# A convolution kernel's factors: one fp32 product against three products of their high and low parts

**Profile.** The page is one execution under the profiler, slowest core; times in us unless marked ns, Lnnn a source line. Parts: engine busy times, 40 slices in busy tenths (PEclk is TensorE's granted clock), DMA queues, the critical chain, the costliest instruction groups (busy, mean ns, idle before and its releaser), DMA issues.

```text
span 193.3 us, 2658 instructions
## 1 busy us (share of the span) xinstructions
PE 188.3 (97%) x937; PEld 157.7 (82%) x937; DVE 125.5 (65%) x163; ACT 90.1 (47%) x143; POOL 69.9 (36%) x111
## 2 busy tenths in 40 slices
PE   7799999999999999999999999999999999999994
PEld 3488887888888888888778888888999999999994
DVE  0699889369976067868006506379989777777743
ACT  2555075444339734334143221766566565565600
POOL 6048830000000377000000000279869867676700
PEclk9999999999999999999999999999999999999999
DMA  6989990000000000000001600045897988888634
GB/s 202 347 295 428 427 416 24 0 0 2 3 2 0 0 2 3 0 0 0 0 2 23 209 0 0 0 120 172 239 330 284 303 265 270 273 267 243 233 119 153
DMA packets 14654, 27.33 MB, mean 141 GB/s; under 512 B 2450, under 2 KB 4914, under 8 KB 13746
## 3 DMA queue, kind: packets, MB, share of 16 engines
q1 hardware_dynamic: 13922, 25.79, 39.0%
q10 hardware_dynamic: 720, 1.38, 2.0%
HBM read 18.69 MB, written 8.47 MB: 141 GB/s over the span
## 4 chain that ended last, share of the span: by engine, by line
PE 95%; DVE 2%; ACT 1%; issue 0%
PE y_ps L539 12%; PE y_ps L540 12%; PE y_ps L541 12%; PE k_ps L604 10%; PE k_ps L606 10%; PE k_ps L605 10%; PE low_ps L533 4%; PE low_ps L534 4%; PE low_ps L535 4%; PE y_ps L546 4%; PE y_ps L555 2%; PE y_ps L563 2%; PE y_ps L559 2%; PE low_ps L512 2%; PE k_ps L593 1%; PE k_ps L541 1%
## 5 line engine op out<-in xcount | busy, mean ns | idle before, releaser
L395 POOL TENSOR_TENSOR t_lo<-w_raw,t_hi 128x512 fp32r<-128x512 f32 x32 | 45.5, 1435 | 61.3 <-ACT t_hi L457 61.3
L741 DVE COPY_PREDICATED low_sel<-lab_mask,low_ps 32x512 f32<-32x512 int32 x32 | 23.3, 730 | 29.4 <-PE low_ps L535 28.4
L604 PE MATMUL k_ps<-xs_hi,t_hi 128*128 128x128 f32 (+3 forms) x130 | 41.6, 320 | 0.2 <-DVE x_all L813 0.2
L606 PE MATMUL k_ps<-xs_lo,t_hi 128*128 128x128 f32 (+3 forms) x130 | 41.7, 321 | 0.0
L605 PE MATMUL k_ps<-xs_hi,t_lo 128*128 128x128 f32 (+3 forms) x130 | 41.6, 320 | 0.0
L539 PE MATMUL y_ps<-x_hi,w_hi 128*128 128x512 f32 x104 | 40.6, 391 | 0.0
L541 PE MATMUL y_ps<-x_lo,w_hi 128*128 128x512 f32 x104 | 40.6, 391 | 0.0
L540 PE MATMUL y_ps<-x_hi,w_lo 128*128 128x512 f32 x104 | 40.6, 390 | 0.0
L753 DVE TENSOR_TENSOR xs_lo<-x_all,xs_hi 128x512 fp32r<-128x512 f32 x32 | 29.9, 938 | 4.7 <-ACT xs_hi L451 4.7
L813 DVE COPY_PREDICATED x_all<-len_mask,k_ps 128x512 f32<-128x512 int32 x31 | 23.2, 750 | 12.2 <-PE k_ps L606 11.9
L451 ACT CAST xs_hi<-x_all 128x512 fp32r<-128x512 f32 x32 | 19.9, 622 | 18.9 <-PE k_ps L606 18.8
(11 more groups left out here) (128 smaller groups left out, 218.7 us busy)
## 6 DMA issues: line engine op xcount, KB each, us to landing
w_raw<-k_pad SPq DMA_DIRECT2D x32, 256.0 KB, 4.3
out<-x_all SPq DMA_DIRECT2D x31, 256.0 KB, 3.6
x_all<-in_xt SPq DMA_DIRECT2D x7, 1024.0 KB, 13.9
w_raw<-in_wt ACTq DMA_DIRECT2D x4, 256.0 KB, 5.3
x_all<-in_xt SPq DMA_DIRECT2D x4, 256.0 KB, 7.4
ab_raw<-in_ab SPq DMA_DIRECT2D x1, 320.0 KB, 3.5
a_raw<-in_a_lab ACTq DMA_DIRECT2D x1, 320.0 KB, 7.2
out<-x_all SPq DMA_DIRECT2D x2, 128.0 KB, 1.7
```

The lines of the kernel that those rows point to most:

```text
L395: g.tensor_tensor(t_lo[:, k % TR, :], t_raw[:, k % RAW, ::-1], f32(t_hi[:, k % TR, :]), ALU.subtract).then_inc(t_lo_done, 1)
L604: mm(o, t_hi[:, u, cols(lag)], xs_hi[:, b, x], start=(lag == 0), stop=False, skip_group_check=True)
L606: return mm(o, t_hi[:, u, cols(lag)], xs_lo[:, b, x], start=False, stop=ends, skip_group_check=True)
L741: v.copy_predicated(low_sel[:], lab_mask[rows, :].unsqueeze(1).to_broadcast([RANK, GH, P]), low_ps[rows, g % 2, :].rearrange("p (h b) -> p ...
```

**Timings so far.**

- Median of 3 runs: 196.37 us (195.5 to 196.44)
- The profiled execution's own time: 195.38 us
- Its span, first to last instruction: 193.3 us
- PE busy: 188.3 us, 97% of the span
- PEld: 157.7 us, 82%
- DVE: 125.5 us, 65%
- ACT: 90.1 us, 47%
- POOL: 69.9 us, 36%
- Granted TensorE clock: 1.00

**Task.**

```python
x = x + (x @ W.T + ((x @ lora_A[labeler]) @ lora_B.T) * 0.5)     # low-rank part chosen per batch row
# second layer, for each of 32 channels h, N = 64 complex states, length 512:
dtA = A * dt[:, None]                     # A = -exp(log_A_real) + 1j * A_imag, dt = exp(log_dt)
Ct = Cc * (jnp.exp(dtA) - 1.0) / A
K = 2.0 * jnp.einsum('hn,hnl->hl', Ct, jnp.exp(dtA[:, :, None] * jnp.arange(L))).real
y = causal_convolution(u, K) + u * D[:, None]     # u is x after the first layer
x = x + y * mask                          # mask: position < length of the row
```

**Change tried.** The two factors are split like every other operand: ScalarE casts `phase[:, 0:1536]` to `fac_hi`, VectorE subtracts it to get `fac_lo`, and TensorE does three one-pass matmuls of 256 columns for each of the four sets in place of the fp32 one. The single-row matmuls go, and with them `k_d`, `k_one` and their memsets. D is loaded as a broadcast to all partitions. GpSimd adds 1 to it and keeps, by an affine select, the places at which a partition holds lag 0 (`d_at`, [128, 32]); after ScalarE's copy of k_ps it adds `d_at` to the lag-0 columns of `k_sb` and signals `k_out` in ScalarE's place.

```diff
-        d_row = sb("d_row", [1, H])
+        d_all = sb("d_all", [P, H])
+        d_at = sb("d_at", [P, H])
...
-        k_d = sb("k_d", [1, H, LA])
-        k_one = sb("k_one", [1, HG])
+        fac_hi = sb("fac_hi", [P, NQ + NP], F32R)
+        fac_lo = sb("fac_lo", [P, NQ + NP], F32R)
...  SyncE
-            sp.dma_start(d_row[:], d_skip.rearrange("(o h) -> o h", o=1)).then_inc(prm_load, 16)
+            sp.dma_start(d_all[:], d_skip.rearrange("(o h) -> o h", o=1).broadcast_to([P, H])).then_inc(prm_load, 16)
...  GpSimd
-            step(g.memset(k_d[:], 0.0))
-            step(g.memset(k_one[:], 1.0))
             pool.wait_ge(prm_load, 16 * 6)
...
-            ts(k_d[:, :, LA - 1], d_row[:], 1.0, 1.0, ALU.add, ALU.mult)
+            ts(d_all[:], d_all[:], 1.0, 1.0, ALU.add, ALU.mult)
+            step(g.affine_select(out=d_at[:].rearrange("p (n j) -> p n j", j=HG),
+                                 in_=d_all[:].rearrange("p (n j) -> p n j", j=HG), compare_op=ALU.is_equal, fill=0.0,
+                                 base=-(LA - 1), pattern=[[0, NG], [-LA, HG]], channel_multiplier=1))
...
             g.nop().then_inc(k_gains, 1)
+            pool.wait_ge(k_copied, 1)
+            at_zero = k_sb[:].rearrange("p n (j b) -> p n j b", b=LB)[:, :, :, LB - 1]
+            g.tensor_tensor(at_zero, at_zero, d_at[:].rearrange("p (n j) -> p n j", j=HG), ALU.add).then_inc(k_out, 1)
...  ScalarE, in the loop over groups, behind evict(g, 1)
+                if g == PE_KGEN:
+                    act.wait_ge(k_factors, 1)
+                    s.copy(fac_hi[:], phase[:, 0:NQ + NP]).then_inc(k_fac_hi, 1)
...
                 if g == PE_KGEN:
                     act.wait_ge(k_product, 1)
-                    s.copy(k_sb[:], k_ps).then_inc(k_out, 1)
+                    s.copy(k_sb[:], k_ps).then_inc(k_copied, 1)
...  TensorE
             def k_matmuls():
-                pe.wait_ge(k_factors, 1)
+                pe.wait_ge(k_fac_hi, 1)
+                pe.wait_ge(k_fac_lo, 1)
                 pe.wait_ge(y_read, CH + 2)
                 for n in range(NG):
-                    pq = phase[:, NQ + n * HG * LA:NQ + (n + 1) * HG * LA]
-                    mm(k_ps[:, n, :], pq, phase[:, n * HG * LB:(n + 1) * HG * LB], start=True, stop=False,
-                       skip_group_check=True)
-                    at_zero = k_ps[:, n, :].rearrange("p (h b) -> p h b", b=LB)[:, :, LB - 1]
-                    last = mm(at_zero, k_d[:, n * HG:(n + 1) * HG, :].rearrange("o h a -> o (h a)"),
-                              k_one[:], start=False, stop=True, skip_group_check=True)
+                    o = k_ps[:, n, :]
+                    rows = slice(NQ + n * HG * LA, NQ + (n + 1) * HG * LA)
+                    at = slice(n * HG * LB, (n + 1) * HG * LB)
+                    mm(o, fac_hi[:, rows], fac_hi[:, at], start=True, stop=False, skip_group_check=True)
+                    mm(o, fac_lo[:, rows], fac_hi[:, at], start=False, stop=False, skip_group_check=True)
+                    last = mm(o, fac_hi[:, rows], fac_lo[:, at], start=False, stop=True, skip_group_check=True)
                 last.then_inc(k_product, 1)
...  VectorE, in the loop over groups, behind the mask's four instructions (g == MASK_GROUP = 5)
+                if g == PE_KGEN:
+                    dve.wait_ge(k_fac_hi, 1)
+                    v.tensor_tensor(fac_lo[:], phase[:, 0:NQ + NP], f32(fac_hi[:]), ALU.subtract).then_inc(k_fac_lo, 1)
```

More of the change, by code:

```diff
@@ L179, in conditioned_residual @@
         k_factors = sem("k_factors")
+        k_fac_hi = sem("k_fac_hi")
+        k_fac_lo = sem("k_fac_lo")
         k_product = sem("k_product")
+        k_copied = sem("k_copied")
         k_out = sem("k_out")
```

**Forecast.** TensorE's one long stream was taken as the bound. Removing 3.77 us and adding 1.47 gains 2.30: 193.1 us from the profiled execution, 194.1 from the median, middle 193.6; range 192.9 to 195.2.

**Outcome.** The kernel now needs 1.7% less time.

The changed kernel takes 192.34 us (median of six runs, 191.81 to 193.27); the kernel before took 196.28 beside it (six runs, 195.23 to 196.45). The ratio is 0.9834, with a 95% interval of 0.981 to 0.9858: 3.3 us faster, 2.8 to 3.7. (The two medians lie 3.9 apart, but the timings of before scatter over 1.2 us, so I go by the ratio.) It was forecast faster, at 193.6 us, with a range of 192.9 to 195.2. The direction came as forecast, and so did the mechanism in the part of TensorE's stream that was changed. The gain was 3.3 us instead of 2.3, above the 1.8 to 2.5 that the prediction held most likely. The profiled execution took 192.58 us, its span is 190.9.

What follows compares the result with a forecast made beforehand.

Steps and rivals of the forecast that it cites:

- the section: TensorE from last base matmul to first low-rank matmul of group 6, around `k_matmuls`; cost 3.77 us to become 1.47, gain 2.30.
- the row of the second layer: Three fp32r matmuls of 256 columns with high, low, high weights, 0.12 us apart; priced the twelve new ones at 1.44 us.
- the way out: After the short new matmuls, the first 512-column matmul on TensorE may take longer: 0 to 0.06 us, taken as 0.03.
- The weighting inside the section: Split of TensorE's removed time: wide fp32 products 2.32 us, single-row products 1.24, slow step to the matmul behind 0.20.
- The covers: Added work off TensorE hides: ScalarE's cast in a 2.15 us gap, VectorE's subtraction, GpSimd's late addition, D's broadcast load.
- The margin of 1.3 us: `fac_lo` done on VectorE at about 94.0, TensorE wants it at 95.3 to 95.5; later delay costs TensorE the excess.
- rival A: New matmuls in `k_matmuls` show their weight loads, 0.31 us each; gain nil, 196.0 us; chance 0.06.
- B: `fac_lo` comes late, TensorE waits on `k_fac_lo` for 0.3 to 0.5 us; gain about 1.8, 194.1 us; chance 0.03.
- D: Gain given back in the second layer, windows or GpSimd's part late for the first channels; 196.0 us; chance 0.03.
- C: D's broadcast load delays x for group 1 and the indices; slower from 3.9 us delay, 198.0 at 6 us; chance 0.04.
- E: GpSimd's added work blocks VectorE for 1.17 us before group 1; gain 1.1, time 194.8 us; chance 0.06.
- the sum: Whole kernel: profiled execution 195.38 - 2.30 = 193.1 us, span 191.0, the 2.1 us around the span unchanged.

**Why the prediction was right, and where it was not.**

**The bound and the section.** TensorE was the bound, and the section lost 2.34 us where 2.30 was forecast. The whole of it arrived: the first channel of the second layer starts 2.05 us earlier than before (126.57 against 128.62), with a start of the program that was 0.28 later. The spacing of the new matmuls, 0.12 us, came exactly from the row of the second layer. The 0.03 us for the way out did not show.

**The weighting inside the section failed.** The step that put 2.32 us on the wide fp32 products and 1.24 on the single rows, with 0.20 behind, read the chain's pieces as prices of the operations in them. The total was right because all of it was removed; for either half alone it would have failed, as the expectations of the two runs with one half did. But the runs show:

| Kernel | Section, us |
|---|---|
| before | 4.23 |
| the same, single rows behind the wide products | 3.37 |
| the same, small products with 128 rows | 3.09 |
| no small products, fp32 kept | 2.19 |
| split, single rows kept | 3.90 |
| split, no small products (the change) | 1.89 |

The single-row products are worth 2.04 us (4.23 - 2.19) and the split 0.30 (2.19 - 1.89). More than half of those 2.04, 1.14 us, goes as soon as the small products have 128 rows like their neighbours (3.09); the other 0.90 is what they cost even then. The title's first part, three one-pass products for one fp32 one, is the smaller part of the gain. The Trainium skill's count ("FP8 and Floating Point Precision", section "TensorE Precision Notes"), four passes for true fp32, gives an estimate of 16 x 0.12 = 1.92 us for the four products. Alone they took 1.54 to the next start, or 1.73 with the 0.19 that the matmul behind them takes longer, so 0.10 to 0.11 per pass. There the count was nearer than the 2.32 that I preferred to it, and still too high.

**The covers held.** ScalarE's cast (1.49 us, forecast 1.47) ran in the gap; `fac_lo` took 1.76 us (1.72) and was ready at 94.2 (94.0). The margin of 1.3 us is confirmed by the run with three subtractions: two more moved the end of the last to 97.49, by 3.6 us, and TensorE started 2.2 us late, at 97.59. GpSimd's late addition cost TensorE nothing, since the second layer starts early by what the section gave. The broadcast of D and the affine select cost nothing that can be told from the scatter of the start. The new matmuls stand 0.12 us apart, so rival A (visible weight loads) did not happen, nor did B and D; C and E did not at the size that they were given. The price of B was put too low for long delays, because a pause of 2 us also costs clock.

**What was missing in the sum.** The prediction let everything but the section stay: 0.95 us of the gain came from two terms that it had put at nothing. "Each channel of the second layer still 1.92 us" was wrong: new tiles moved t_hi and t_lo by 10,336 bytes and the step became 1.90, 0.6 us in all. The kernel before gets this, and somewhat more (1.893), from unused tiles alone, so it is shown to come from the places and not from the new work. Another 0.35 us lie outside the span (2.09 against 1.72); in the runs without single-row products it is 1.7 to 1.9, in those with them 1.95 to 2.2, and what it consists of stays open. 2.34 + 0.6 + 0.35 = 3.3 us, against 3.3 and 3.0 measured. The two profiles by themselves show less, spans 2.4 us apart, because the one of after began about 0.3 late and its last store took 0.2 longer; the mean spans, 193.5 (24 runs) and 190.7 (six), lie 2.8 apart. The lower end of the range had no room for either term. That 193.6 still came as near as it did is partly luck: from the median of before the forecast gain gives 194.1, and going halfway to the sum for the profiled execution (193.1) took 0.5 off, which stood in for some of what was missing.

**Left open.** Why the place of the t tiles sets TensorE's pace, and by which rule. Sorted by how far t_hi and t_lo lie from their place in the kernel before, modulo 128 bytes:

| Moved by, modulo 128 | Step, us |
|---|---|
| 0 | 1.92 (before, with 10,240 bytes, 128 rows, single rows last); 1.907 (split only, changed kernel with 32 bytes) |
| 32 | 1.913 (before with 32 bytes) |
| 96 | 1.893 (before with 96 bytes, places only, 1 + D only, three subtractions); 1.90 (the change, twice) |

So the offset is not all of it: the two kernels at 1.907 have the offset of the kernel before, and the changed kernel and the one with three subtractions have all tiles in the same places and differ by 0.007 us. The best measured version remains the change itself, level with its half that only moves 1 + D.

**What to carry to other kernels.**

A tiny matmul in a dense stream is not priced by its own record: take it out, or pad a single row with zeros to the 128 rows of its neighbours, before you change the data type of the large ones. When the chain shows two kinds of work in turn, its pieces are prices of the alternation, and a sum is safe only if all of it goes. Adding or dropping tiles moves the others, and here that moved the time by as much as a quarter of the change's gain; a copy of the old kernel with the new places tells it apart.

**What the hardware showed that was not expected.**

- Four fp32 products of 256 columns in a row took 1.54 us, 0.385 each, and the matmul behind them 0.19 us more than usual; with a single-row product behind each they took 0.52 to 0.63 by starts.
- A small fp32 product of 8 columns took 0.14 us with 128 rows of weights and 0.31 with one; a one-pass product of 512 columns with 96 rows took the 0.23 of one with 128.
- 96 unused bytes ahead of the weights' tiles changed the pace of the same 12 matmuls from 1.92 to 1.893 us, in every channel; 10,240 bytes did not.
- A pause of 2.06 us on TensorE was followed by a stretch at 1.2 GHz (granted 0.64 and 0.83 in two windows of 2.5 and 4.9 us) and cost 3.2 us of time.
